# A mixture-of-experts tile whose two result blocks get a bank each, with both adds ahead of the next gathers

## The chip, the cores and the metric

One core of one Trainium2 chip runs the whole program. The metric is the device time of one execution in microseconds. The engines are named as in the profile: PE is TensorE (PEld its weight loads), DVE VectorE, ACT ScalarE, POOL GpSimd, SP SyncE, which here only issues DMAs.

## The reference

A block of a network on x of shape (4, 1024, 256): a modulated layer norm, a gated recurrence with a projection, and then a feed-forward layer with eight experts, of which each token uses two. Cut to what matters here:

```python
h = _layernorm(x) * (1 + cb) + sb
gate_scores = softmax(h @ Wg + bg)
topk_scores, topk_idx = jax.lax.top_k(gate_scores, 2)      # combine_w from these
for e in range(8):
    y = gelu(h @ W1[e] + b1[e]) @ W2[e] + b2[e]            # 256 -> 1024 -> 256
    output = output + y * combine_w[..., e:e + 1]
return x + gb * output
```

The reference computes each expert for every token; the kernel computes it for the tokens that chose it.

## The kernel before

The first stage (to about 290 us of the span) does norm, recurrence and projection in 8 groups of 512 tokens, stores x after the first residual into the output, and scatters the normed rows with their metadata (token number, weights, batch) to a list per expert in DRAM. The second stage, the experts' stage, is what the change touches. It runs over tiles of 256 rows of such a list: 36 tiles in the traced execution, 32 of them with two blocks of 128 rows ("full") and 4 with one ("half"). The first 7 are written out for experts 0 and 1, the rest are loops over a counted number of tiles for each expert, where waits compare with registers.

Each matrix is split into a high and a low part of fp32r, so a product takes three matmuls (high by high, high by low, low by high). For a full tile PE does, in program order:

- layer 1, chunk f = 0 to 7 of the hidden layer (`layer1`, 6 matmuls of 256 columns each, into `mm`); from f = 4 on each chunk first waits for `hidden_low`, that is for the DVE to have taken the low part `hl` of chunk f - 4 out of the same `mm`;
- layer 2, chunk f - 4 behind chunk f (`layer2`, 6 matmuls, three for each block of rows, both blocks into the one bank `yb[0]`); at f = 4 it also waits for `y_taken`, the DVE's emptying of `yb`;
- after chunk 4 of layer 2, `turn`: four transposes of the rows of the next tile (`xin`); then chunks 5, 6 and 7 of layer 2.

ACT makes the gelu twice (`hh` high part, `mm` full). In its program the DVE takes `hl` of the eight chunks, then `low_rows` (low part of the turned rows), waits for `gb_loaded`, and runs `columns`, which overwrites `xm` (the metadata of the rows) and so must come behind the gather that reads its indices from `xm`. Then comes `result`: add the bias `b2` to the whole `yb` (`ytmp`, L1520), and for each block copy its token numbers (`tokb`) and multiply by the weight and by the gathered row of gb (`ysb`, L1528), which raises `y_ready`. Behind it stands chunk 0 of the next tile.

POOL does the indirect DMAs of a tile. `add` adds a block's 128 rows `ysb` into the output rows in DRAM (L658, 128 KB). The second add waits until the first has landed (`y_sent0`), and the first add of the next tile until the second has (`y_sent1`), as two blocks may hold the same token. `gather` fetches the rows of gb for the next tile (L653, two DMAs of 128 rows into `gbr`); it needs `columns` (`meta_copied`), and both blocks of `ysb` made, since `gbr` is read for them. In the first tile of an expert POOL also splits a part of the next weights (L277) ahead of the adds, and in four of the first seven tiles it scatters rows (`send`, L616).

SP loads the rows of the tile after next's turn once `columns` and `turn` are done, and the weights.

Of the kernel before, what the change touches and what calls it, by code (L numbers as in the profile page):

```python
# [9 lines left out]
ALU = mybir.AluOpType  # L10
# [3 lines left out]
D = 256  # L14
# [3 lines left out]
NF = FF // 128  # L18
# [27 lines left out]
    "total_counted", "counts_ready", "gate_diff", "gate_sigmoid", "weights_ready", "pad_places", "pads_sent0",  # L46
    "pads_sent1", "few_ready", "pads_done", "meta_made", "meta_copied", "gb_loaded", "tick_pool", "tick_sp",
    "raw_loaded0", "raw_loaded1", "split_high1", "split_high2", "split_low1", "split_low2", "rows_loaded",
    "rows_turned", "rows_high", "rows_low", "layer1_done", "gelu_done", "hidden_low", "layer2_done", "y_taken",
    "y_ready", "y_sent0", "y_sent1", "dve_a", "dve_b", "dve_c", "dve_d", "act_own", "pool_own",  # L50
)

# [1 line left out]
def build(nc, x, rms, split, W_K, W_ugg, W_out, Wg, bg, W1, b1, W2, b2, c, wmod, out):  # L54
# [9 lines left out]
    with ExitStack() as ctx:  # L64
# [59 lines left out]
        yb = [ctx.enter_context(nc.psum_tensor(f"yb{i}", [128, 512], F32)) for i in range(2)]  # L124
# [12 lines left out]
        SH, SL = [None, None], [None, None]  # L137
# [38 lines left out]
        hl = sb(ctx, "hl", [128, NF, TE], F32R)  # L176
        hh = sb(ctx, "hh", [128, NF, TE], F32R)
        ysb = sb(ctx, "ysb", [128, 2, D])
        ytmp = sb(ctx, "ytmp", [128, 2, D])
# [20 lines left out]
        S = {name: ctx.enter_context(nc.semaphore("s_" + name)) for name in SEMAPHORES}  # L200
# [8 lines left out]
        def bc(ap, j):  # L209
            return ap.unsqueeze(1).to_broadcast([128, j, ap.shape[-1]])  # L210
# [296 lines left out]
        def pool_program(e):  # L507
# [140 lines left out]
            due, grow, to_registers = counter(e, "pool", ("y_ready", "meta_copied", "y_sent0", "y_sent1", "gb_loaded"))  # L648

            def gather():  # L650
                due("meta_copied", 1)
                for j in range(2):
                    e.indirect_dma_start(out=gbr[:, j, :], out_offset=None, in_=modd.rearrange("b (n d) -> (b n) d", d=D),  # L653
                                         in_offset=bass.IndirectOffsetOnAxis(ap=xm[:, j, 5:6].bitcast(I32), axis=0))\
                        .then_inc(S["gb_loaded"], 16)
# [6 lines left out]
            def add_first():  # L662
                due("y_ready", 1)
                due("y_sent0")
                due("y_sent1")
                add(0)

            def add_second():
                due("y_sent0", 16)
                add(1)  # L670
                grow("y_sent1", 16)
# [3 lines left out]
            for i in range(NE):  # L675
                if i == 0:
                    e.wait_ge(S["x2_stored0"], 16 * (NG // 2))
                    e.wait_ge(S["x2_stored1"], 16 * (NG // 2))
                if i in (2, 3):
                    send(g - 1, i - 2)  # L680
                if i in (4, 5):
                    send(g, i - 4)
                add_first()
                if i == 0:
                    ln2_modulate_half(0)
                    ln2_modulate_half(1)
                due("y_ready", 1)
                gather()
                add_second()

            e.wait_ge(S["pad_places"], 2)
            e.wait_ge(S["few_ready"], 1)
# [10 lines left out]
            for n in range(E):  # L703
                def tile(first, parts):
                    if first and n + 1 < E:
                        e.wait_ge(S["split_low1"], 4 * (n + 2))
                        e.wait_ge(S["split_low2"], 4 * (n + 1) + 1)
                        for q in range(5, 8):
                            split_low(e, n + 1, q)
                    add_first()  # L710
                    if parts == 2:
                        due("y_ready", 1)
                    gather()
                    if parts == 2:
                        add_second()
                    else:
                        grow("y_sent0", 16)

                if n:
                    tile(True, 2)  # L720
                more_tiles(e, ks, n, tile)
# [236 lines left out]
        def pe_program(e):  # L958
            due, grow, to_registers = counter(e, "pe", ("hidden_low", "y_taken", "rows_loaded", "rows_low"))
# [112 lines left out]
            def layer2(n, f, parts):  # L1072
                w2h, w2l = (t[n % 2][:, 2048:4096].rearrange("p (c n) -> p c n", c=NF) for t in (SH, SL))
                if f >= 4:
                    due("hidden_low", 1)
                for j in range(parts):
                    for t, (a, b) in enumerate(((hh, w2h), (hh, w2l), (hl, w2h))):
                        i = e.matmul(yb[0][:, j * D:(j + 1) * D], a[:, f, j * 128:(j + 1) * 128], b[:, f, :],  # L1078
                                     start=(f == 0 and j == 0 and t == 0), stop=(f == NF - 1 and t == 2),
                                     skip_group_check=True)  # L1080
                i.then_inc(S["layer2_done"], 1)

            e.wait_ge(S["const_made"], 6)
            e.wait_ge(S["vec_loaded"], 64)
# [46 lines left out]
            for i in range(NE):  # L1131
                n = early(i)
                if i == NE0:
                    split_done(e, 1)
                due("rows_low", 1)
                for f in range(NF):
                    if i == 0 and f < 4:
                        emptied, _ = KINDS[f]
                        e.wait_ge(S[emptied], 4 * NG)
                    layer1(n, f)  # L1140
                    if i == 0 and f == 1:
                        turn_h2_half(g - 1, 1)
                        project(g, 3)
                    if i == 0 and f == 3:
                        logits(g - 1)
                    if i == 0 and f == 4:
                        e.wait_ge(S["split_low2"], 4)
                        e.wait_ge(S["x2_ready"], NG)
                    if i == 1 and f == 1:
                        rank(g - 1)  # L1150
                    if i == 1 and f == 6:
                        turn_h2_half(g, 0)
                    if i == 2 and f == 0:
                        turn_h2_half(g, 1)
                    if i == 2 and f == 2:
                        logits(g)
                    if i == 3 and f == 0:
                        rank(g)
                    if f >= 4:
                        if f == 4 and i:  # L1160
                            due("y_taken", 1)
                        layer2(n, f - 4, 2)
                layer2(n, NF - 4, 2)
                turn()
                for f in range(NF - 3, NF):
                    layer2(n, f, 2)

            e.wait_ge(S["counts_ready"], 2)
            ks = counts_of(e)
# [1 line left out]
            for n in range(E):  # L1171
                if n:
                    split_done(e, n)

                def tile(first, parts):
                    due("rows_low", 1)
                    lag = 4 if parts == 2 else 6
                    for f in range(NF):
                        layer1(n, f)
                        if f == lag:  # L1180
                            due("y_taken", 1)
                        if f >= lag:
                            layer2(n, f - lag, parts)
                    layer2(n, NF - lag, parts)
                    turn()
                    for f in range(NF - lag + 1, NF):
                        layer2(n, f, parts)

                if n:
                    tile(True, 2)  # L1190
                more_tiles(e, ks, n, tile)

        def dve_program(e):
            due, grow, to_registers = counter(e, "dve", ("gelu_done", "rows_high", "layer2_done", "y_taken", "y_sent0", "y_sent1",
                                                         "rows_loaded", "gb_loaded", "dve_d"))
            def rsqrt(v, y, a):
                yield from lk(e, e.tensor_scalar(a.bitcast(I32), v.bitcast(I32), 1, None, ALU.logical_shift_right), "dve_a")
# [295 lines left out]
            def mark(ins):  # L1493
                ins.then_inc(S["dve_d"], 1)
# [21 lines left out]
                    mark(e.tensor_reduce(tokn[:, :], xm[:, :, 4].bitcast(I32).unsqueeze(2), AX, ALU.max))  # L1516

            def result(b2row, parts, fresh):
                due("layer2_done", NF)
                e.tensor_tensor(ytmp[:, 0:parts, :], yb[0][:, 0:parts * D].rearrange("p (j d) -> p j d", j=parts),  # L1520
                                bc(b2row, parts), ALU.add).then_inc(S["y_taken"], 1)
                due("y_taken", 1)
                for j in range(parts):
                    if not fresh:
                        due("y_sent1" if j else "y_sent0", 16)
                    mark(e.tensor_reduce(tokb[:, j:j + 1], tokn[:, j:j + 1].unsqueeze(2), AX, ALU.max))
                    due("dve_d", 1)
                    e.scalar_tensor_tensor(ysb[:, j, :], ytmp[:, j, :], wB[:, j:j + 1], gbr[:, j, :],  # L1528
                                           ALU.mult, ALU.mult).then_inc(S["y_ready"], 1)
# [131 lines left out]
```

## Time and profile before

| | |
|---|---|
| runs (3) | 734.96 to 737.47 us, median 737.08 us |
| the profiled execution, its own time | 735.85 us |
| its span in the trace | 734.0 us |
| PE busy | 694.3 us, 95% of the span |
| DVE, ACT, POOL busy | 502.6, 420.5, 400.0 us |
| mean granted clock of TensorE | 0.981 |
| the experts' stage | from about 290 us to the end |

The span is what the trace covers; the execution's own time has 1.85 us more around it. A busy PE says that matmuls were under way, not that they ran at the engine's peak. Idle time of an engine that others don't wait for costs nothing.

### The profile page before, as it was taken

The page shows a single profiled execution, that of the slowest core. Times are in us where ns is not written, and L with a number is a line of the kernel's source. Part 1 is how long each engine was busy: PE and PEld are TensorE (multiplying, and loading weights), DVE is VectorE, ACT ScalarE, POOL GpSimd, SP SyncE. Part 2 cuts the span into 40 slices and gives each one's busy share as a digit, 9 for nine tenths or more (in the row PEclk, how much of TensorE's full clock was granted, in tenths as well). Part 3 has the DMA queues.
Part 4 walks back from the last instruction along what each step waited for, and adds up shares of the span by engine and source line. Part 5 has one row for each costly group of instructions (what it writes and reads, how often), then busy time and mean ns, then how long its engine had stood idle before and what let it go on. Part 6 is the DMA issues. An engine that isn't in the chain of part 4 may idle for free.

```text
span 734.0 us, 16194 instructions
## 1 busy us (share of the span) xinstructions
PE 694.3 (95%) x4856; PEld 641.4 (87%) x4856; DVE 502.6 (68%) x1751; ACT 420.5 (57%) x1058; POOL 400.0 (55%) x317
## 2 busy tenths in 40 slices
PE   5799999999999999999699999999999999999992
PEld 2578888888888889899699999999999999999992
DVE  5879779997978787778455565466775565565551
ACT  4555656556464656657345565565666566566560
POOL 1165536796757468458634363445755364464443
PEclk9799999999999999999899999999999999999996
DMA  8371011302202423365633633675643645443433
GB/s 308 103 239 46 13 59 58 103 31 87 82 8 88 137 82 103 98 143 114 149 69 61 135 62 63 125 181 138 175 74 65 152 97 127 75 66 65 73 67 45
DMA packets 50603, 72.77 MB, mean 99 GB/s; under 512 B 5968, under 2 KB 42396, under 8 KB 50528
## 3 DMA queue, kind: packets, MB, share of 16 engines
q0 software_dynamic: 16480, 27.28, 20.3%
q1 hardware_dynamic: 34048, 44.60, 19.2%
q8 instruction: 34, 0.56, 0.3%
q14 instruction: 41, 0.34, 0.1%
HBM read 48.85 MB, written 23.01 MB: 98 GB/s over the span
## 4 chain that ended last, share of the span: by engine, by line
PE 78%; DVE 7%; DMA 6%; issue 5%; POOL 2%; ACT 1%; SPq 0%; DVEq 0%; POOLq 0%; ACTq 0%
PE yb L1078 23%; PE mm L973 21%; PE mm L1068 20%; PE yb L998 7%; DMA gbr<-mod_rows,xm 2%; PE tp L1059 2%; PE tp L1032 2%; DMA out_x<-ysb,tokb 1%; DVE ytmp L1520 1%; PE tp L988 1%; DMA x2b<-in_L_ffn_b 1%; POOL gbr L653 1%; DVE ysb L1528 1%; PE tp L1009 1%; DMA h2all<-in_L_wmod 1%
## 5 line engine op out<-in xcount | busy, mean ns | idle before, releaser
L905 ACT ACTIVATE hh<-mm,vT 128x256 fp32r<-128x256 f32 (+1 forms) x288 | 135.6, 471 | 140.0 <-PE mm L1068 135.9
L658 POOL DMA_INDIRECT out_x<-ysb,tokb x68 | 110.2, 1620 | 174.8 <-DVE ysb L1528 136.8
L1499 DVE TENSOR_TENSOR hl<-mm,hh 128x256 fp32r<-128x256 f32 (+1 forms) x288 | 116.1, 406 | 100.9 <-ACT mm L906 92.1
L1068 PE MATMUL mm<-fh,SH 128*128 128x256 f32 x576 | 164.6, 286 | 11.6 <-DVE hl L1499 11.5
L1068 PE MATMUL mm<-fh,SL 128*128 128x256 f32 x576 | 161.5, 280 | 0.0
L1068 PE MATMUL mm<-fl,SH 128*128 128x256 f32 x576 | 161.5, 280 | 0.0
L1078 PE MATMUL yb<-SH,hh 128*128 128x256 f32 x544 | 156.1, 287 | 0.0
L1078 PE MATMUL yb<-SL,hh 128*128 128x256 f32 x544 | 152.8, 281 | 0.0
L1078 PE MATMUL yb<-SH,hl 128*128 128x256 f32 x544 | 152.8, 281 | 0.0
L906 ACT ACTIVATE mm<-mm,vT 128x256 f32<-128x256 f32 (+1 forms) x288 | 126.8, 440 | 0.0
L1068 PEld LDWEIGHTS mm<-fh,SH 128*128 128x128 f32 x576 | 109.7, 190 | 14.6 <-DVE hl L1499 14.2
L1068 PEld LDWEIGHTS mm<-fl,SH 128*128 128x128 f32 x576 | 109.7, 191 | 0.0
L1068 PEld LDWEIGHTS mm<-fh,SL 128*128 128x128 f32 x576 | 109.5, 190 | 0.0
L973 PE MATMUL mm<-xh,WH 128*128 128x512 f32 x256 | 107.7, 421 | 1.4 <-DVE xl L1256 1.4
L1078 PEld LDWEIGHTS yb<-SH,hh 128*128 128x128 f32 x544 | 103.5, 190 | 0.0
L1078 PEld LDWEIGHTS yb<-SL,hh 128*128 128x128 f32 x544 | 103.4, 190 | 0.0
L1078 PEld LDWEIGHTS yb<-SH,hl 128*128 128x128 f32 x544 | 103.3, 190 | 0.0
L973 PE MATMUL mm<-xh,WL 128*128 128x512 f32 x256 | 101.5, 396 | 0.0
L973 PE MATMUL mm<-xl,WH 128*128 128x512 f32 x256 | 101.5, 396 | 0.0
L653 POOL DMA_INDIRECT gbr<-mod_rows,xm x74 | 76.0, 1028 | 22.7 <-issue 21.9
L616 POOL DMA_INDIRECT disp_x<-h2all,pos x64 | 62.8, 980 | 20.1 <-issue 17.6
L998 PE MATMUL yb<-wog,og 128*128 128x256 f32 x256 | 60.4, 379 | 0.0
(226 smaller groups left out, 1160.4 us busy)
## 6 DMA issues: line engine op xcount, KB each, us to landing
xin<-disp_x SPq DMA_DIRECT2D x74, 132.0 KB
wraw<-in_L_ffn_W SPq DMA_DIRECT2D x8, 1024.0 KB, 6.0
h2all<-in_L_ffn_W SPq DMA_DIRECT2D x8, 1024.0 KB, 5.6
xb<-in_L_attn_x SPq DMA_DIRECT2D x8, 512.0 KB, 4.2
out_x<-x2b SPq DMA_DIRECT2D x8, 512.0 KB, 4.4
mb<-mod_rows SPq DMA_DIRECT2D x3, 768.0 KB, 6.2
wraw<-in_L_attn_W_ugg SPq DMA_DIRECT2D x1, 1536.0 KB, 11.4
gbr<-mod_rows,xm POOLq DMA_INDIRECT x74, 3.8
```

The source lines that it names most:

```text
L616: e.indirect_dma_start(out=Xd, out_offset=bass.IndirectOffsetOnAxis(ap=p[:, j:j + 1], axis=0), in_=h2all[:, j, :], in_offset=None).then_in ...
L653: e.indirect_dma_start(out=gbr[:, j, :], out_offset=None, in_=modd.rearrange("b (n d) -> (b n) d", d=D), in_offset=bass.IndirectOffsetOnAx ...
L658: e.indirect_dma_start(out=out_rows, out_offset=bass.IndirectOffsetOnAxis(ap=tokb[:, j:j + 1], axis=0), in_=ysb[:, j, :], in_offset=None, ...
L905: e.activation(hh[:, f, c_], mm[f % 4][:, c_], ACT.Gelu_apprx_tanh, bias=bias)
L906: e.activation(mm[f % 4][:, c_], mm[f % 4][:, c_], ACT.Gelu_apprx_tanh, bias=bias)\
L973: i = e.matmul(mm[q][:, :], a[:, k, c0:c0 + 128], b[g % 2][:, k, :], start=(k == 0 and t == 0), stop=(k == 1 and t == 2))
L998: i = e.matmul(yb[j // 2][:, (j % 2) * D:(j % 2 + 1) * D], og[:, n % 2, j * 128:(j + 1) * 128], wog[(g // 2) % 2][:, hc, :], start=(hc == ...
L1032: i = e.matmul(o[:, j * E:(j + 1) * E], h2T[:, k, j * 128:(j + 1) * 128], wg[:, k, :], start=(k == 0), stop=(k == 1))
L1059: i = e.transpose(rowsT[:, k, j * 128:(j + 1) * 128], xin[:, j, k * 128:(k + 1) * 128], ident[:, :])
L1068: i = e.matmul(mm[f % 4][:, 0:TE], a[:, k, f * 128:(f + 1) * 128], b[:, k, :], start=(k == 0 and t == 0), stop=(k == 1 and t == 2))
L1078: i = e.matmul(yb[0][:, j * D:(j + 1) * D], a[:, f, j * 128:(j + 1) * 128], b[:, f, :], start=(f == 0 and j == 0 and t == 0), stop=(f == N ...
L1499: e.tensor_tensor(hl[:, f, w_], mm[f % 4][:, w_], hh[:, f, w_].bitcast(F32), ALU.subtract)\
```

## The change

There are three edits. The blocks of a tile write to `yb[0]` and `yb[1]`, each with its own accumulation group. The last three chunks of layer 2 are issued block by block (`layer2_end`): nine matmuls for block 0, then nine for block 1, with a new semaphore `block_done` between them; `result` on the DVE takes block 0 after `block_done` and block 1 after all chunks, each with its own bias add of 256 columns. On POOL, `add_second` stands ahead of `gather`, in the written-out tiles (where the second half of the last group's modulation, L605 and L606, now also stands behind it) and in the loops.

```diff
@@ pool_program, the written-out tiles
                 add_first()
+                due("y_ready", 1)
+                add_second()
                 if i == 0:
                     ln2_modulate_half(0)
                     ln2_modulate_half(1)
-                due("y_ready", 1)
                 gather()
-                add_second()
@@ pool_program, the loops
                     add_first()
                     if parts == 2:
                         due("y_ready", 1)
-                    gather()
-                    if parts == 2:
                         add_second()
                     else:
                         grow("y_sent0", 16)
+                    gather()
@@ pe_program
+            def layer2_end(n, first, parts):
+                w2h, w2l = (t[n % 2][:, 2048:4096].rearrange("p (c n) -> p c n", c=NF) for t in (SH, SL))
+                for j in range(parts):
+                    for f in range(first, NF):
+                        if j == 0 and f >= 4:
+                            due("hidden_low", 1)
+                        for t, (a, b) in enumerate(((hh, w2h), (hh, w2l), (hl, w2h))):
+                            i = e.matmul(yb[j][:, 0:D], a[:, f, j * 128:(j + 1) * 128], b[:, f, :],
+                                         start=False, stop=(f == NF - 1 and t == 2))
+                        if j == parts - 1:
+                            i.then_inc(S["layer2_done"], 1)
+                    if j == 0 and parts == 2:
+                        i.then_inc(S["block_done"], 1)
...
                 turn()
-                for f in range(NF - 3, NF):
-                    layer2(n, f, 2)
+                layer2_end(n, NF - 3, 2)
@@ dve_program
             def result(b2row, parts, fresh):
-                due("layer2_done", NF)
-                e.tensor_tensor(ytmp[:, 0:parts, :], yb[0][:, 0:parts * D].rearrange("p (j d) -> p j d", j=parts),
-                                bc(b2row, parts), ALU.add).then_inc(S["y_taken"], 1)
-                due("y_taken", 1)
                 for j in range(parts):
+                    if j == 0 and parts == 2:
+                        due("block_done", 1)
+                    else:
+                        due("layer2_done", NF)
+                    i = e.tensor_tensor(ytmp[:, j, :], yb[j][:, 0:D], b2row, ALU.add)
+                    if j == parts - 1:
+                        i.then_inc(S["y_taken"], 1)
+                        due("y_taken", 1)
+                    else:
+                        mark(i)
+                        due("dve_d", 1)
                     if not fresh:
                         due("y_sent1" if j else "y_sent0", 16)
```

In POOL's program, a full tile in a loop reads before as follows (`out_x<-ysb` is an add, `gbr<-mod_rows` a gather; the brackets name the semaphores that the instruction, or the one issued with it, waits for):

```order
L658 DMA out_x<-ysb,tokb 4096x256 [waits s_y_ready,s_y_sent0,s_y_sent1]
L316 REGISTER_ALU
L316 REGISTER_ALU [waits s_y_ready]
L653 DMA gbr<-mod_rows,xm 128x256 [waits s_meta_copied]
L653 DMA gbr<-mod_rows,xm 128x256
L316 REGISTER_ALU
L658 DMA out_x<-ysb,tokb 4096x256 [waits s_y_sent0]
```

The same place after the change:

```order
L658 DMA out_x<-ysb,tokb 4096x256 [waits s_y_ready,s_y_sent0,s_y_sent1]
L316 REGISTER_ALU
L316 REGISTER_ALU [waits s_y_ready]
L658 DMA out_x<-ysb,tokb 4096x256 [waits s_y_sent0]
L316 ISA
L653 DMA gbr<-mod_rows,xm 128x256 [waits s_meta_copied]
L653 DMA gbr<-mod_rows,xm 128x256
```

The wait for `y_sent0` moved from behind the two gathers to ahead of them.

On the DVE, the end of a full tile in a loop before:

```order
L316 REGISTER_ALU [waits s_gb_loaded]
L1265 TENSOR_REDUCE xm<-xin 128x16 [waits s_rows_loaded]
L316 REGISTER_ALU
L1520 TENSOR_TENSOR ytmp<-yb,x2b 128x512 [waits s_layer2_done]
L316 REGISTER_ALU
L316 REGISTER_ALU [waits s_y_taken]
L1526 TENSOR_REDUCE tokb<-tokn 128x1 [waits s_y_sent0]
```

And after the change, to the same instruction of block 1:

```order
L316 REGISTER_ALU [waits s_gb_loaded]
L1276 TENSOR_REDUCE xm<-xin 128x16 [waits s_rows_loaded]
L316 REGISTER_ALU
L1535 TENSOR_TENSOR ytmp<-yb,x2b 128x256 [waits s_block_done]
L316 REGISTER_ALU
L316 REGISTER_ALU [waits s_dve_d]
L1544 TENSOR_REDUCE tokb<-tokn 128x1 [waits s_y_sent0]
L316 REGISTER_ALU
L1546 SCALAR_TENSOR_TENSOR ysb<-ytmp,wB,gbr 128x256 [waits s_dve_d]
L316 REGISTER_ALU
L1535 TENSOR_TENSOR ytmp<-yb,x2b 128x256 [waits s_layer2_done]
```

The one bias add of 512 columns became two of 256, each ahead of its own block; the wait for the gathers (`gb_loaded`) stands ahead of `columns` and of both blocks, as it did.

## Rows read from the trace of the kernel before

**Rows 1.** The page, part 1: busy us (share of the span), instructions, by engine.
```profile
PE 694.3 (95%) x4856; PEld 641.4 (87%) x4856; DVE 502.6 (68%) x1751; ACT 420.5 (57%) x1058; POOL 400.0 (55%) x317
```

**Rows 2.** Waits, whole span: waiter, line, releaser: us in total, times, longest.
```profile
POOL out_x L658 <- DMA out_x<-ysb,tokb: 16.9, 10, 3.1
...
PE mm L1068 <- DVE hl L1499: 11.5, 10, 5.6
...
DVE xm L1265 <- DMA gbr<-mod_rows,xm: 7.2, 5, 2.1
```

**Rows 3.** The chain that ended last, a full tile: start us, us, what.
```profile
602.42 2.15 PE yb L1078 x18
604.57 3.61 PE mm L1068 x30
...
614.38 2.15 PE yb L1078 x18
```

**Rows 4.** DVE timeline, end of that tile: start, us, line, operation [idle before].
```profile
603.70 0.16 DVE L1265 TENSOR_REDUCE xm<-xin 128x16 f32<-128x16 f32 x1
604.61 0.69 DVE L1520 TENSOR_TENSOR ytmp<-yb,x2b 128x512 f32<-128x512 f32 x1 [0.75 <-PE yb L1078]
...
606.20 0.48 DVE L1528 SCALAR_TENSOR_TENSOR ysb<-ytmp,wB,gbr 128x256 f32<-128x256 f32 x1
606.73 0.42 DVE L1499 TENSOR_TENSOR hl<-mm,hh 128x256 fp32r<-128x256 f32 x1
```

**Rows 5.** POOL timeline, 589 to 620 us (the add at 595.61 is a half tile's).
```profile
589.02 0.98 POOL L653 DMA_INDIRECT gbr<-mod_rows,xm  x1 [0.30 <-issue]
...
595.61 1.58 POOL L658 DMA_INDIRECT out_x<-ysb,tokb  x1 [3.31 <-issue]
...
607.13 1.63 POOL L658 DMA_INDIRECT out_x<-ysb,tokb  x1 [1.57 <-DVE ysb L1528]
...
610.34 0.96 POOL L653 DMA_INDIRECT gbr<-mod_rows,xm  x1 [0.30 <-issue]
611.71 1.61 POOL L658 DMA_INDIRECT out_x<-ysb,tokb  x1 [0.41 <-issue]
619.10 1.57 POOL L658 DMA_INDIRECT out_x<-ysb,tokb  x1 [5.78 <-DVE ysb L1528]
```

**Rows 6.** Line L658 (the adds, 68 DMAs): from issue to landing.
```profile
DMA to landing us min/median/max: 3.8/3.9/5.2
```

**Rows 7.** Line L653 (the gathers, 74 DMAs): from issue to landing.
```profile
DMA to landing us min/median/max: 3.0/3.8/4.7
```

**Rows 8.** DVE timeline, end of the half tile at 593 us.
```profile
593.25 0.17 DVE L1265 TENSOR_REDUCE xm<-xin 128x16 f32<-128x16 f32 x1 [1.67 <-DMA gbr<-mod_rows,xm]
593.35 0.42 DVE L1520 TENSOR_TENSOR ytmp<-yb,x2b 128x256 f32<-128x256 f32 x1
```

**Rows 9.** POOL timeline over the experts' stage: adds, and one gather (tile 0's).
```profile
302.76 1.64 POOL L658 DMA_INDIRECT out_x<-ysb,tokb  x1 [9.21 <-DVE ysb L1528]
...
310.01 1.01 POOL L653 DMA_INDIRECT gbr<-mod_rows,xm  x1
...
317.36 1.58 POOL L658 DMA_INDIRECT out_x<-ysb,tokb  x1 [3.14 <-DVE ysb L1528]
...
355.15 1.61 POOL L658 DMA_INDIRECT out_x<-ysb,tokb  x1 [0.30 <-issue]
...
373.62 1.79 POOL L658 DMA_INDIRECT out_x<-ysb,tokb  x1 [4.88 <-DVE ysb L1528]
...
399.63 1.58 POOL L658 DMA_INDIRECT out_x<-ysb,tokb  x1 [7.75 <-DVE ysb L1528]
...
722.98 1.57 POOL L658 DMA_INDIRECT out_x<-ysb,tokb  x1 [5.58 <-DVE ysb L1528]
...
727.54 1.61 POOL L658 DMA_INDIRECT out_x<-ysb,tokb  x1 [0.39 <-issue]
```

**Rows 10.** Windows: PE, PEld, DVE, ACT, POOL busy (count), PEclk, DMA share, GB/s.
```profile
361.00:365.00 4.00, 3.96 (x20) 3.96 (x21) 3.11 (x18) 0.81 (x2) 2.81 (x2) 0.55 0.32 45
```

More of the change, by code:

```diff
@@ L48 @@
     "raw_loaded0", "raw_loaded1", "split_high1", "split_high2", "split_low1", "split_low2", "rows_loaded",
-    "rows_turned", "rows_high", "rows_low", "layer1_done", "gelu_done", "hidden_low", "layer2_done", "y_taken",
+    "rows_turned", "rows_high", "rows_low", "layer1_done", "gelu_done", "hidden_low", "layer2_done", "block_done", "y_taken",
     "y_ready", "y_sent0", "y_sent1", "dve_a", "dve_b", "dve_c", "dve_d", "act_own", "pool_own",
@@ L1077, in layer2 @@
                     for t, (a, b) in enumerate(((hh, w2h), (hh, w2l), (hl, w2h))):
-                        i = e.matmul(yb[0][:, j * D:(j + 1) * D], a[:, f, j * 128:(j + 1) * 128], b[:, f, :],
-                                     start=(f == 0 and j == 0 and t == 0), stop=(f == NF - 1 and t == 2),
-                                     skip_group_check=True)
+                        i = e.matmul(yb[j][:, 0:D], a[:, f, j * 128:(j + 1) * 128], b[:, f, :],
+                                     start=(f == 0 and t == 0), stop=(f == NF - 1 and t == 2))
                 i.then_inc(S["layer2_done"], 1)
+            def layer2_end(n, first, parts):
[5 more added lines that the diff above has]
+                        for t, (a, b) in enumerate(((hh, w2h), (hh, w2l), (hl, w2h))):
+                            i = e.matmul(yb[j][:, 0:D], a[:, f, j * 128:(j + 1) * 128], b[:, f, :],
+                                         start=False, stop=(f == NF - 1 and t == 2))
[3 more added lines that the diff above has]
+                        i.then_inc(S["block_done"], 1)
             e.wait_ge(S["const_made"], 6)
@@ L1185, in tile @@
                     turn()
-                    for f in range(NF - lag + 1, NF):
-                        layer2(n, f, parts)
+                    layer2_end(n, NF - lag + 1, parts)
                 if n:
@@ L1193, in dve_program @@
         def dve_program(e):
-            due, grow, to_registers = counter(e, "dve", ("gelu_done", "rows_high", "layer2_done", "y_taken", "y_sent0", "y_sent1",
+            due, grow, to_registers = counter(e, "dve", ("gelu_done", "rows_high", "layer2_done", "block_done", "y_taken", "y_sent0", "y_sent1",
                                                          "rows_loaded", "gb_loaded", "dve_d"))
```

## The prediction

> **What bounds the kernel now.** I read the busy times first: PE is busy for 95% of the span [rows 1], so work off PE matters only where PE waits for it, and at the end. The waits come next: in the whole experts' stage PE's first matmul of a chunk waits for the DVE's `hl` for 11.5 us, of which one wait is 5.6 us [rows 2] (it stands behind a load of the biases that the change doesn't touch). That leaves about 6 us that a quicker end of a tile could win back. The chain then shows what a full tile takes: the last 18 matmuls of layer 2 begin at 602.42 and again at 614.38, so 11.96 us a tile, in which 96 matmuls go at about 0.12 us each [rows 3].
>
> Now the work beside PE. The DVE's `result` begins when layer 2 ends, and chunk 0's `hl` stands behind it, at 606.73 to 607.15 [rows 4]. PE needs that for chunk 4, 24 matmuls or 2.9 us behind the end of layer 2 at 604.57, so at 607.45 [rows 3]. This is nearly a tie: `result` has at most 0.3 us to spare.
>
> The other thing to see is a ring that goes through POOL, the DMA queue and the DVE. `columns` may not run before the gathers have landed, and `result` stands behind `columns`; the next tile's adds need `result`, and the gathers stand behind an add. Before the change, the second gather starts 3.21 us after the first add (610.34 against 607.13) [rows 5], lands 3.8 us later [rows 7], so 7.0 us after the first add. In a full tile `columns` then runs when PE is near the end of layer 2 (603.70) [rows 4], 3.4 us ahead of the add at 607.13 [rows 5]; of a period of 11.97 us between adds (607.13 to 619.10) that leaves 12.0 - 3.4 - 7.0 = 1.5 us of slack. Only ahead of half tiles, where PE needs less, does the ring bind already: five waits of `columns` for the gather [rows 2].
>
> **The change part by part.** *Bank for each block, and the last chunks block by block.* The number of matmuls is the same. Nine of them (1.08 us) now lie behind block 0, so its bias add may begin about 1.1 us earlier; it is an add of 256 columns, 0.42 us as in a half tile [rows 8] against 0.69 for 512 columns [rows 4]. Behind the end of layer 2 there then remain 0.42 + 0.15 + 0.48 and the waits between, 1.2 us in place of 2.1. The second bias add and a wait cost the DVE some 0.25 us, hidden by the nine matmuls; without that cover they would come to 0.25 us a tile. The low part of chunk 7 is needed six matmuls (0.7 us) earlier. PE's waits for `hl` are all at layer 1's line [rows 2], so layer 2 has cover there of a size that I don't know; if it were gone, PE would lose up to 0.7 us in a tile, which the slack that PE gets below would swallow. Taken alone, these edits bring the adds 1.0 us forward and are worth at most the 6 us of waits.
>
> *The second add ahead of the gathers.* This is the expensive part. The second add waits for the first to land. Before, the gathers were issued in that time: first add to second add is 4.58 us [rows 5], and it is the landing of 3.9 [rows 6] with about 0.7 us until POOL goes on, not the gathers, that makes it so long (POOL idles 0.41 ahead of the second add where 0.30 is the plain gap [rows 5], and in ten tiles it plainly waits [rows 2]). So the add doesn't move forward, and what stood in its shadow moves behind it. Queued behind the waiting add are two gathers, and behind these in the ring `gb_loaded`, `columns`, `result`, and chunk 0's `hl`, for which PE waits at chunk 4; also the load of the next rows on SP, which needs `columns`, but isn't used until `turn` at the end of a tile.
>
> The new ring, from first add to first add of the next tile:
>
> - first add to second add: 4.58 as in the row; ten of the 32 pairs waited longer [rows 2], so I take 4.7. Bounds: 4.5 (landing 3.8) and 5.9 (landing 5.2) [rows 6].
> - second add to second gather: 3.2, as it is from first add to second gather now [rows 5].
> - second gather to the next first add, when `columns` waits for it: 595.61 - 589.02 = 6.59 [rows 5]. That tile's result is one block with the 256-column add [rows 8], so it is just the path that block 0 will have. It holds a landing of about 4.1 (589.02 to 593.2); the median is 3.8 [rows 7], so I take 6.4. Bounds: 5.5 (landing 3.0) and 7.2 (landing 4.7).
>
> The sum is 14.3 us, between 13.2 and 16.3, against PE's 11.96. The ring becomes the bound of every tile that follows a full one, and PE waits about 2.3 us in each. POOL's other work of a tile (the scatters of four written-out tiles, the weight split in an expert's first) now begins when the second gather is issued, 4.7 + 3.2 + 1.0 = 8.9 us into the ring; the 5.4 us that are left hide it, and what it takes beyond them would come on top.
>
> What the Trainium skill says to this: its page "DMA: Bandwidth & Descriptors", section "Rules for kernel authors", wants a DMA issued early and its semaphore waited for late, which speaks against this order; the row of 4.58 us shows that very overlap at work before. In the section "Anatomy of one DMA" the same page fits a DMA of this path as 2.0 us and the bytes at 436 GB/s, an estimate of 2.3 us for 128 KB, where the row has 3.9; with 2.3 the ring would be 12.7 and the total about 766 us.
>
> *The sum.* The loops have 28 intervals between first adds, from 399.63 to 722.98 [rows 9], 323.35 us; 4 follow a half tile and take about 11.3 each (595.61 to 607.13 is one, 11.52 [rows 5]), so 24 follow a full tile and take 278 us. At 14.3 they take 343: **+65**. After a half tile the ring has no second add (3.2 + 6.4 is under PE's time), and PE's next tile ends its block 0 about 1 us earlier, less a little: 4 x -0.7 = **-3**.
>
> The seven written-out tiles: tile 0 goes from 302.76 to its gather at 310.01, 7.25 us; now the second add is 4.6 behind the first, and the modulation and the gathers follow as before: 4.6 + 7.25 + 1.3 + 6.4 = 19.6 in place of 14.6 (302.76 to 317.36), **+5**. Three tiles to 355.15: 42.9 in place of 37.8, **+5**. The next one holds the load of the biases (18.5 us, to 373.62); PE decides there, and block 0 comes 1 us earlier: **-1**. Two more to 399.63: 14.3 and 14.5 in place of 26.0, **+3** [rows 9].
>
> Start: the first add comes **-1**. End: from the last first add at 722.98 to the second at 727.54 [rows 9], then its landing (3.9) and 2.6 more to the span's end at 734.0. Now two idle gathers of the last tile stand last: second add + 3.2 + 3.8 + 2.6, **+3**.
>
> Total: 65 - 3 + 5 + 5 - 1 + 3 - 1 + 3 = **+76**. On the profiled execution's 735.85 us this gives **812 us**; the median of the runs is 1.2 us above that execution, which changes nothing here.
>
> PE's clock may fall in the waits. After the 5.6 us wait the granted clock was 0.55 over 361 to 365 us [rows 10], so part of it at 1.2 of 2.4 GHz; four microseconds at that are worth 1.8. From a gather's landing PE needs 2 us (593.25 to the chunk's start in that half tile, by its DVE steps), 1 for the second block and 72 matmuls with the transposes, 9.1: 12.1, and with the lost 1.8 it is 13.9, still under 14.3. So the ring covers it.
>
> **The rivals.**
>
> *The add's landing shrinks when no gather follows it at once.* For it: gathers of the same size land in 3.0 at best [rows 7]. Against it: the second adds, behind which nothing is issued for microseconds, are in the same 68, whose least is 3.8 [rows 6]. With 3.0 the ring is 13.5 and the total falls by 0.8 x 29 = 23, to 789. The page's 2.3 us would be the extreme of this, and I give that 3 in 100.
>
> *The landings grow.* Loads of weights and rows share the DMA engines; 5.2 has been seen [rows 6]. In every tile that would be 15.5, +1.2 x 29: 848.
>
> *Faster.* The gathers' delay stays hidden, and the earlier block 0 wins back PE's waits: 736 - 6 - 1 = 729. It decides at a ring of 11.96, that is at 2.35 us from first to second add; an add occupies POOL alone for 1.6 [rows 5], so its landing would have to be over about when its issue is. No add in the rows does that.
>
> *The change does nothing on balance.* With 2.5 us from add to add the ring and PE would tie. This lies between the former and the first, and has as little for it.
>
> **How the numbers follow.** The forecast (ring of 13.6 to 15.0, so 812 with 29 x 0.7 = 20 to either side and a few us for the written-out tiles) has 0.84; a ring shorter than that, by quick landings, 0.06; a longer one, or PE's clock costing more than its slack, 0.07; no change 0.01; faster 0.02. The range for 8 in 10 is 787 to 836. A change under 0.3%, about 2 us, could not be told from none. Faster 0.02, same 0.01, slower 0.97.
>
> **What the changed profile would show.** First adds 14.3 us apart in loops of full tiles, 4.5 to 4.8 from first to second add with POOL waiting for the DMA in nearly all of 32 full tiles, second gathers 3.2 behind the second add; `columns` waiting for the gather in nearly every tile, some 2 us each; PE waiting for `hl` about 2.3 us a tile, 65 to 75 us in all; PE's busy share near 87%. Block 0's bias add of 0.42 us beginning before layer 2 ends would be seen only in tiles behind a half one. I am wrong if adds follow each other within 3 us, or if `columns` doesn't wait.

## The result

The changed kernel takes 835.1 us (median of 10 runs, 831.46 to 837.31) against 736.32 us before (10 runs, 734.53 to 737.82): 1.134 of the time before, 95% interval 1.132 to 1.136. The profiled execution took 836.52 us with a span of 834.8, so the loss, span against span, is 100.8 us. 76 us were forecast (812 us). The time lies in the range, 1 us from its upper end.

In the page of the changed kernel, part 1 (busy us, share of the span, instructions) answers to [rows 1]:

```profile
PE 725.0 (87%) x4856; PEld 668.4 (80%) x4856; DVE 509.1 (61%) x1783; ACT 421.3 (50%) x1058; POOL 400.2 (48%) x317
```

Part 4 of that page, the shares of the chain that ended last by engine:

```profile
PE 34%; DMA 32%; issue 12%; POOL 9%; DVE 9%; ACT 2%; POOLq 1%; DVEq 0%; SPq 0%; ACTq 0%
```

PE does the same 4856 matmuls, but its share falls from 95% to 87%, and only a third of the time that sets the end still goes through it. DMA, POOL and `issue` (time in which an engine waited for nothing that the profile shows) hold more than half. The waits of the changed kernel (waiter, line, releaser: us in total, times, longest) answer to [rows 2]:

```profile
POOL out_x L658 <- DMA out_x<-ysb,tokb: 118.0, 31, 7.3
...
DVE xm L1276 <- DMA gbr<-mod_rows,xm: 88.9, 30, 6.4
...
PE mm L1067 <- DVE hl L1510: 74.6, 29, 9.4
```

These are the three waits of the forecast: POOL waits for an add to land 31 times (there are 32 full tiles), `columns` for the gathers in 30 tiles, and PE for `hl` 74.6 us in place of 11.5. PE's busy time also grew, by 30.7 us for the same matmuls: part of them ran at a lower granted clock (the mean over 415 to 822 us is 0.93, where the loops had 1.00 before).

One ring on POOL's timeline of the changed kernel (start us, us, what, [idle before <- releaser]), which answers to [rows 5]; below it a ring with a long pair, a half tile with what comes behind it, and the end:

```profile
764.68 1.61 POOL L658 DMA_INDIRECT out_x<-ysb,tokb  x1 [5.23 <-issue]
769.36 1.57 POOL L658 DMA_INDIRECT out_x<-ysb,tokb  x1 [3.07 <-DMA out_x<-ysb,tokb]
771.23 1.00 POOL L653 DMA_INDIRECT gbr<-mod_rows,xm  x1 [0.30 <-issue]
772.54 0.99 POOL L653 DMA_INDIRECT gbr<-mod_rows,xm  x1 [0.30 <-issue]
778.18 1.62 POOL L658 DMA_INDIRECT out_x<-ysb,tokb  x1 [4.65 <-issue]
...
501.11 1.61 POOL L658 DMA_INDIRECT out_x<-ysb,tokb  x1 [5.07 <-issue]
507.74 1.57 POOL L658 DMA_INDIRECT out_x<-ysb,tokb  x1 [5.02 <-DMA out_x<-ysb,tokb]
...
517.68 1.61 POOL L658 DMA_INDIRECT out_x<-ysb,tokb  x1 [5.76 <-DVE ysb L1546]
...
446.24 1.63 POOL L658 DMA_INDIRECT out_x<-ysb,tokb  x1 [5.22 <-issue]
...
458.54 1.63 POOL L658 DMA_INDIRECT out_x<-ysb,tokb  x1 [2.36 <-issue]
...
822.36 1.61 POOL L658 DMA_INDIRECT out_x<-ysb,tokb  x1 [5.06 <-issue]
827.05 1.56 POOL L658 DMA_INDIRECT out_x<-ysb,tokb  x1 [3.08 <-DMA out_x<-ysb,tokb]
...
830.22 0.99 POOL L653 DMA_INDIRECT gbr<-mod_rows,xm  x1 [0.31 <-issue]
```

In the first ring the second add stands 4.68 us behind the first (such a stretch, from first to second add, is called a pair below), the second gather 3.18 behind that, and the next first add 5.64 behind the gather: 13.5 us, the shortest of the 24 in the loops. (The second add idles 3.07 us for a landing; before it idled 0.41, because the gathers were issued in that time.) The chain of the same ring (start us, us, what) shows that nothing else decides it:

```profile
764.68 3.86 DMA out_x<-ysb,tokb
...
769.36 0.96 POOL out_x L658
...
771.23 1.00 POOL gbr L653
...
772.54 3.16 DMA gbr<-mod_rows,xm
...
775.92 0.43 DVE ytmp L1535
...
776.65 0.50 DVE ysb L1546
...
778.18 3.69 DMA out_x<-ysb,tokb
```

No row of PE stands in it: the landing of the first add (3.86), the issues on POOL, the landing of the second gather (3.16), block 0's result on the DVE, and then the next add.

### The profile page after: what moved, and what is told of

Its sections match the earlier page's. It is cut to its first block, busy times and chain, and to the rows that moved or that the text cites. A ratio compares the mean times of both kernels' runs of the same rounds, so it can differ in the third digit from the quotient of the medians.

```text
span 834.8 us, 16278 instructions
## 1 busy us (share of the span) xinstructions
PE 725.0 (87%) x4856; PEld 668.4 (80%) x4856; DVE 509.1 (61%) x1783; ACT 421.3 (50%) x1058; POOL 400.2 (48%) x317
## 4 chain that ended last, share of the span: by engine, by line
PE 34%; DMA 32%; issue 12%; POOL 9%; DVE 9%; ACT 2%; POOLq 1%; DVEq 0%; SPq 0%; ACTq 0%
PE mm L972 18%; DMA out_x<-ysb,tokb 16%; DMA gbr<-mod_rows,xm 14%; PE yb L997 6%; POOL gbr L653 4%; POOL out_x L658 4%; PE mm L1067 3%; PE yb L1077 3%; DVE ytmp L1535 2%; DVE ysb L1546 2%; PE tp L1031 1%; PE tp L987 1%; DMA x2b<-in_L_ffn_b 1%; DVE tokb L1544 1%; PE tp L1008 1%
## 5 line engine op out<-in xcount | busy, mean ns | idle before, releaser
L658 POOL DMA_INDIRECT out_x<-ysb,tokb x68 | 110.2, 1620 | 277.4 <-DMA out_x<-ysb,tokb 118.0
L1067 PE MATMUL mm<-fh,SH 128*128 128x256 f32 x576 | 174.3, 303 | 74.7 <-DVE hl L1510 74.6
L1067 PEld LDWEIGHTS mm<-fh,SH 128*128 128x128 f32 x576 | 117.6, 204 | 80.8 <-DVE hl L1510 80.7
L1067 PE MATMUL mm<-fl,SH 128*128 128x256 f32 x576 | 169.0, 293 | 0.0
L1067 PEld LDWEIGHTS mm<-fl,SH 128*128 128x128 f32 x576 | 118.0, 205 | 0.0
L1067 PEld LDWEIGHTS mm<-fh,SL 128*128 128x128 f32 x576 | 117.3, 204 | 0.0
L1077 PE MATMUL yb<-SH,hl 128*128 128x256 f32 x332 | 97.6, 294 | 0.0
L1077 PE MATMUL yb<-SL,hh 128*128 128x256 f32 x332 | 97.6, 294 | 0.0
L653 POOL DMA_INDIRECT gbr<-mod_rows,xm x74 | 76.5, 1033 | 22.4 <-issue 21.6
L616 POOL DMA_INDIRECT disp_x<-h2all,pos x64 | 62.5, 976 | 20.1 <-issue 17.5
L1077 PEld LDWEIGHTS yb<-SH,hh 128*128 128x128 f32 x332 | 68.1, 205 | 0.0
L1077 PEld LDWEIGHTS yb<-SL,hh 128*128 128x128 f32 x332 | 67.7, 204 | 0.0
L1077 PEld LDWEIGHTS yb<-SH,hl 128*128 128x128 f32 x332 | 67.4, 203 | 0.0
```

What stands on the lines that cost most here:

```text
L616: e.indirect_dma_start(out=Xd, out_offset=bass.IndirectOffsetOnAxis(ap=p[:, j:j + 1], axis=0), in_=h2all[:, j, :], in_offset=None).then_in ...
L658: e.indirect_dma_start(out=out_rows, out_offset=bass.IndirectOffsetOnAxis(ap=tokb[:, j:j + 1], axis=0), in_=ysb[:, j, :], in_offset=None, ...
L1067: i = e.matmul(mm[f % 4][:, 0:TE], a[:, k, f * 128:(f + 1) * 128], b[:, k, :], start=(k == 0 and t == 0), stop=(k == 1 and t == 2))
L1077: i = e.matmul(yb[j][:, 0:D], a[:, f, j * 128:(j + 1) * 128], b[:, f, :], start=(f == 0 and t == 0), stop=(f == NF - 1 and t == 2))
```

## The experiments

**Which part loses the time?** The change has two halves: the banks and the order of layer 2 (the block edits), and POOL's order. Each was run alone. First the block edits with POOL's order of before:

```
-                due("y_ready", 1)
-                add_second()
                 if i == 0:
...
+                due("y_ready", 1)
                 gather()
+                add_second()
...
+                    gather()
+                    if parts == 2:
                         add_second()
...
-                    gather()
```

> The changed kernel with POOL's order of before (gathers between the two adds). Theory (the order alone makes the loss, and the earlier block 0 wins back what PE waited for at the end of tiles): 729 us, first to second add 4.6 us, columns hardly waiting for gathers, PE's waits for hl down from 11.5 us to about 6 (the load of the biases). Rival (the second bias add, the extra semaphore and the earlier need of the last low parts cost time on PE): 738 us or more, with PE waiting for hl in layer 2. A second rival (the two banks and the block order make the loss): near 835.

Measured: 734.42 us (12 runs), 0.998 of before (0.997 to 0.9995), with before at 735.44. Then POOL's new order put into the kernel of before, the rest left as it was:

```
                 add_first()
+                due("y_ready", 1)
+                add_second()
...
                 gather()
-                add_second()
```

> The kernel before with nothing changed but POOL's order (both adds ahead of the gathers). Theory: the whole loss is here, and some more than in the changed kernel, since the bias add of 512 columns (0.69 in place of 0.42 us) now stands in the ring: 29 intervals of 0.27 us more, 843 us. Rival (the loss needs the block-wise edits): 736 us.

Measured: 845.04 us (4 runs), 1.151 of before (1.147 to 1.155). So the whole loss, and 10 us more, lies in POOL's order; the block edits are worth some 10 us in that order and about 1 us in the old one, where 729 us was expected. The 843 expected for POOL's order alone came near for another reason than 0.27 us a ring. By the first adds in the two traces (spans 842.4 and 834.8, 7.6 us apart) the 24 rings behind full tiles have the same mean, 14.92 us without the block edits and 14.96 with them. 4.4 us lie behind the four half tiles (52.5 against 48.1) and 3.7 ahead of the loops. Why the block edits bring so little in the old order is seen on the DVE's timeline of the kernel with the block edits alone, at the end of a full tile (answers to [rows 4]):

```profile
614.55 0.69 DVE L1273 TENSOR_TENSOR fl<-tp,fh 128x512 fp32r<-128x512 f32 x1 [1.16 <-ACT fh L833]
615.16 0.16 DVE L1277 TENSOR_REDUCE xm<-xin 128x16 f32<-128x16 f32 x1
615.24 0.41 DVE L1536 TENSOR_TENSOR ytmp<-yb,x2b 128x256 f32<-128x256 f32 x1
...
616.36 0.42 DVE L1536 TENSOR_TENSOR ytmp<-yb,x2b 128x256 f32<-128x256 f32 x1
...
617.72 0.42 DVE L1511 TENSOR_TENSOR hl<-mm,hh 128x256 fp32r<-128x256 f32 x1
```

PE begins the next tile's layer 1 at 615.87, which is the end of layer 2. Block 0's bias add could begin 1.1 us ahead of that, but it stands behind the low part of the next tile's rows (`fl`) and `columns` and begins 0.63 ahead; block 1 then begins 0.49 behind the end of layer 2, and `hl` 1.85 behind it. Before it was 2.16 (604.57 [rows 3] to 606.73 [rows 4]). The gain is 0.3 us in this tile, not 0.9. PE's waits for `hl`, without the one behind the load of the biases, fell only from 5.9 us (11.5 - 5.6 [rows 2]) to 5.1 (9.4 - 4.3).

**Is it the wait for the landing?** Here the second block is added into a tensor of its own, so the second add needs no wait, while POOL's order stays that of the change:

```
-                e.indirect_dma_start(out=out_rows, out_offset=bass.IndirectOffsetOnAxis(ap=tokb[:, j:j + 1], axis=0),
+                e.indirect_dma_start(out=own_rows if j else out_rows, out_offset=bass.IndirectOffsetOnAxis(ap=tokb[:, j:j + 1], axis=0),
...
             def add_second():
-                due("y_sent0", 16)
+                grow("y_sent0", 16)
```

> The changed kernel, in which the second block of a tile is added into a tensor of its own (which gets a copy of the rows after the first residual in the first stage), so that the second add need not wait for the first; the output then lacks the second blocks. POOL's order stays: both adds, then the gathers. Theory (the wait for a landing that stands ahead of the gathers makes the loss, not their place behind a second issue): first to second add 1.9 us, ring 1.9 + 3.2 + 6.4 = 11.5 us, under PE's 11.96; 736 us, give or take 4 for the copy's stores. Rival (the gathers' later place, 1.9 us, is itself enough to make them late): 750 us or more, with columns waiting for gathers in most tiles.

Measured: 742.83 us (4 runs), 1.009 of before (1.006 to 1.011; before 736.09). POOL's timeline in it:

```profile
637.81 1.62 POOL L662 DMA_INDIRECT out_x<-ysb,tokb  x1 [5.84 <-issue]
639.74 1.57 POOL L662 DMA_INDIRECT own_rows<-ysb,tokb  x1 [0.30 <-issue]
641.62 1.01 POOL L657 DMA_INDIRECT gbr<-mod_rows,xm  x1 [0.30 <-issue]
642.93 0.99 POOL L657 DMA_INDIRECT gbr<-mod_rows,xm  x1 [0.30 <-issue]
650.75 1.61 POOL L662 DMA_INDIRECT out_x<-ysb,tokb  x1 [6.83 <-issue]
```

The same four DMAs in the same order, but the pair takes 1.93 us in place of 4.68, the tile 12.94 here, and POOL has 6.83 us to spare. 835.1 - 742.8 = 92 us of the loss are the wait for a landing inside a chain of issues, not the order as such. The expectation of 736 was missed by some 7 us. The first add came at 305.17 in place of 302.24, behind a first stage that also stores a copy; and the gathers are still 1.9 us later than before, which shows ahead of the four half tiles (PE waits 2.30, 1.26, 1.17 and 2.26 us there, where it had 0.86, 0.51, 0.46 and 0.33). That is 3 and 5 us.

The Trainium skill's page "DMA: Bandwidth & Descriptors", section "Rules for kernel authors", wants, for an overlap, a DMA issued early and waited for late; these 92 us agree. The same section of the Trainium skill has an accumulating DMA wait for the semaphore of an earlier one on the same bytes; no run here shows an add that was lost, and taking that wait away over the same rows wasn't tried.

**Why 14.96 us and not 14.3?** In the changed kernel 14 of the 24 pairs of the loops take 4.5 to 4.8 us; nine take 5.7 to 6.7. Ahead of each of the nine SP had issued a load of weights 0.5 to 1.2 us earlier, as in SP's timeline of the changed kernel (`xin` are the next rows; the add is that of 501.11):

```profile
499.29 1.29 SPq L425 DMA_DIRECT2D xin<-disp_x  x2
500.63 0.42 SPq L351 DMA_DIRECT2D h2all<-in_L_ffn_W  x1
```

The loads of experts 2 to 7 were cut to an eighth of their columns, in the changed kernel and, as a control, in the kernel of before:

```
+                w = 1024 if n < 2 else 128
-                e.dma_start(raw[:, 0:2048].rearrange("p (c n) -> p c n", c=2),
-                            W1[n].rearrange("(c p) n -> p c n", p=128)).then_inc(S[f"raw_loaded{n % 2}"], 16)
+                e.dma_start(raw[:, 0:2048].rearrange("p (c n) -> p c n", c=2)[:, :, 0:w],
+                            W1[n].rearrange("(c p) n -> p c n", p=128)[:, :, 0:w]).then_inc(S[f"raw_loaded{n % 2}"], 16)
...
+                w = D if n < 2 else 32
```

> The changed kernel, in which the weight loads of experts 2 to 7 fetch an eighth of the columns (so it computes with partly stale weights). In the changed kernel first to second add is about 4.7 us in most tiles and 5.7 to 6.7 in the nine loop tiles in which SP issued such a load some 0.5 to 1.2 us ahead of the first add. Theory (the load in the queue makes that add land late, and the ring passes it on): these nine fall to 4.7, as do tiles 0 and 1 in part, and the time falls by 14 to 19 us to about 817 us. Rival (the long landings come from the adds themselves, from the row loads or from PE's clock): the long pairs stay and so does the time, 835 us.

> The kernel before, in which the weight loads of experts 2 to 7 fetch an eighth of the columns (so it computes with partly stale weights). Control for the same cut in the changed kernel, which took 16 us off. Theory (in the order of before an add that lands late behind such a load lies beside the gathers and PE's work): first to second add falls to 4.6 us in the tiles where it was 5.1 to 6.2, and the time stays within 2 us of 735. Rival (the loads cost time by themselves, in either order): 725 us or less.

Measured: 818.89 us for the changed kernel (4 runs; 1.112, 1.110 to 1.115), 16 us less; 736.53 for the kernel of before (12 runs; 1.000, 0.999 to 1.001), whose 24 pairs in the loops fell from a mean of 4.88 us to 4.72. POOL's timeline of the changed kernel with small loads, at the pair which the load of 500.63 had lengthened:

```profile
495.59 1.61 POOL L660 DMA_INDIRECT out_x<-ysb,tokb  x1 [5.09 <-issue]
500.22 1.57 POOL L660 DMA_INDIRECT out_x<-ysb,tokb  x1 [3.02 <-DMA out_x<-ysb,tokb]
```

It takes 4.63 in place of 6.63, and the 24 pairs have a mean of 4.80 in place of 5.33. So a large load issued just ahead of an add makes it land late. In the old order late landings cost nothing, since the gathers are issued before POOL waits: with the block edits alone the 24 pairs have a mean of 5.30 us, as long as here, and that kernel takes 734.4 us. In the ring each one is passed on.

**Gathers first of all.** If what hurts is the gathers behind a landing, they could go ahead of both adds:

```
-                add_first()
-                due("y_ready", 1)
-                add_second()
+                due("y_ready", 2)
...
                 gather()
+                add_first()
+                add_second()
```

> The changed kernel with the gathers ahead of both adds: they wait for both blocks of the result, then for no DMA. Theory (the ring only binds where an add's landing lies in it): the second gather is issued 1.3 us behind the first, the adds begin 2.6 us later than in the kernel with the gathers between, which costs nothing until the last tile: 731 us, no wait of columns for gathers even ahead of half tiles. Rival (the adds, now last, become the bound through the next tile's first add, which waits for the second to land): 745 us or more, with POOL's waits for the DMA in most tiles.

Measured: 779.06 us (5 runs), 1.059 of before (1.057 to 1.061). The 731 us expected fell, and the rival named beside it held. The chain of this kernel, one tile of it:

```profile
702.00 3.87 DMA out_x<-ysb,tokb
...
706.69 4.14 DMA out_x<-ysb,tokb
...
710.86 0.17 DVE tokb L1543
711.05 0.50 DVE ysb L1545
...
713.86 0.98 POOL gbr L653
...
715.15 3.81 DMA out_x<-ysb,tokb
```

Now the gathers wait for both blocks' results, and block 1's result may be written only when the second add of the tile before has landed. So both landings lie in one ring: 702.00 to 715.15 is 13.2 us, above PE's 11.96. The ring is closed by a buffer that comes free late, not by an issue.

**A version that beats both.** The largest single wait of PE in the experts' stage, 5.6 us in the kernel of before [rows 2] and 4.3 with the block edits alone, is behind the load of the biases of experts 1 to 7. With the block edits and POOL's old order, that load was issued two tiles earlier:

```
                 if i == 3:
                     load_w2(2)
+                if i == 4:
...
+                    e.dma_start(b2b[:, 1:E, :].rearrange("p e d -> p (e d)"),
...
-            e.dma_start(b2b[:, 1:E, :].rearrange("p e d -> p (e d)"),
```

> The kernel with the block-wise edits alone, in which also the load of the biases of experts 1 to 7 is issued two tiles earlier, when its place in the tile buffers is already free. In that kernel PE waits 4.3 us for it at 356 us and then runs at half clock for some 4 us. Theory (nothing else is late there): both go, 6 us, 728 us. Rival (the load, earlier, collides with the scatters of rows or the adds, or the next thing is late at once): 732 to 735 us.

Measured: 727.9 us (6 runs), 0.989 of before (0.986 to 0.992). PE's wait in it, for the whole experts' stage:

```profile
PE mm L1069 <- DVE hl L1512: 5.0, 8, 1.2
```

9.4 us with the block edits alone, 5.0 here, and none longer than 1.2. Of the 6.5 us between the two times 4.4 are this wait; over the 20 us around it (352 to 372) the granted clock was 0.83 with the block edits alone and is 1.00 here.

## Why the prediction was right, and where it was off

*The mechanism held.* POOL's order makes a ring of two landings, the ring and not PE sets the pace, and the two gathers behind the waiting add are what is late next. The two runs with half of the change each, and the one with rows of its own, show it. The sizes were off by 24.8 us, span against span, and it was luck that the time stayed in the range: it is 0.9 us inside, and without the two terms that were off the other way (-2.2 and -1.6) it would have been outside:

| part, first add to first add | forecast | measured | off by |
|---|---|---|---|
| start | -1 | -0.5 | +0.5 |
| tile 0 | 19.6 | 19.9 | +0.3 |
| three written-out tiles | 42.9 | 47.7 | +4.8 |
| tile with the bias load | 17.5 | 18.9 | +1.4 |
| two more | 28.8 | 26.6 | -2.2 |
| 24 in the loops, behind full tiles | 343 | 359.0 | +16 |
| 4 behind half tiles | 42.5 | 48.1 | +5.6 |
| end | +3 | +1.4 | -1.6 |

*The ring, 14.3 us forecast, is 14.96 in the mean of 24.* Second add to second gather is 3.2 in nearly all, as forecast; second gather to the next first add has a mean of 6.37 (6.4). **First add to second add was mis-sized: 5.33 in place of 4.7.** The difference, 0.63 x 24, is 15 us, and 14 of them stand in the nine pairs behind a load of weights. The trace of before already held late landings: the same 24 pairs have a mean of 4.88 us there, not 4.7, with seven above 5.0. (Of the ten waits [rows 2] nine are those of second adds; the tenth, 3.1 us at 421.74, is a half tile's only add.) The longest pair in a loop before takes 6.19 us:

```profile
502.17 1.62 POOL L658 DMA_INDIRECT out_x<-ysb,tokb  x1 [1.31 <-DVE ysb L1528]
...
508.36 1.61 POOL L658 DMA_INDIRECT out_x<-ysb,tokb  x1 [2.02 <-DMA out_x<-ysb,tokb]
```

A load had been issued at 500.93. The nine pairs behind loads had a mean of 5.27 us before, with the load 1.2 to 2.2 us ahead of the first add; here they have 6.26, with the load 0.5 to 1.2 us ahead. That the nearer load is what makes the landing later was not run by itself. Line L658 (the adds) in the changed kernel:

```profile
DMA to landing us min/median/max: 3.7/3.9/8.1
```

The median is that of [rows 6], the longest was 5.2 there. The rival of shorter landings fell (the least landing of an add is 3.7 us). With it fell the total of 766 us by the fit in the Trainium skill's page "DMA: Bandwidth & Descriptors", section "Anatomy of one DMA" (an estimate of 2.3 us a DMA). The rival of growing landings named the loads but put them into every tile at 5.2 us (its sum makes 847, not 848); they stand in about one tile in three, at more.

One long pair, 5.99 us at 807.13, has no load ahead of it, and the run with small loads shows it again (6.03). It is no late landing: the chain of the changed kernel has the add landed after 3.83 us, and then 1.89 us on POOL in which no instruction shows, where the ring at 764.68 has 0.56:

```profile
807.13 3.83 DMA out_x<-ysb,tokb
...
811.00 1.89 issue
```

What POOL did in that time stays open.

*After half tiles, -3 us forecast, +2.8 measured* (45.3 before). "PE's next tile ends its block 0 about 1 us earlier" fits (with POOL's order alone the four took 52.5 us, 1.1 more each), but it left out PE's clock. A half tile has half the work, so the wait behind it can be longer, and PE came out of it at a lower clock. The chain of the changed kernel behind the half tile at 446 us, where PE had waited 5.15 us:

```profile
445.88 1.65 PE mm L1067 x6
447.53 1.28 PE yb L1077 x6
448.81 1.28 PE mm L1067 x6
450.09 0.83 PE yb L1077 x6
450.92 0.71 PE mm L1067 x6
```

24 matmuls take 5.04 us here, where 24 at 0.12 take 2.88. The windows say the same (PE, PEld, DVE, ACT, POOL busy (count), PEclk, DMA share, GB/s); the second row is two full tiles, whose waits (2.44 and 2.30 us) left the clock at 1.00:

```profile
445.00:452.00 7.00, 6.12 (x35) 6.12 (x36) 6.88 (x23) 2.97 (x7) 4.23 (x3) 0.63 0.41 77
...
736.00:764.00 28.00, 24.21 (x206) 23.61 (x204) 12.52 (x43) 15.33 (x39) 10.37 (x8) 1.00 0.30 49
```

Behind a half tile there is one add and no second landing, so PE itself is the bound (12.3 us) and the 2.2 us lost are paid. It happened in three of the four, behind waits of 4.16 to 5.15 us; the fourth, behind 2.32 us, kept its clock and took 11.25. The length of the wait alone doesn't settle it: behind a full tile's wait of 2.13 us (to 487.38) the granted clock was 0.55 over the next 3.6 us. In full tiles "the ring covers it" held: of 24 rings 10 had a mean granted clock of 0.79 to 0.90, and their last part (gather to first add) is 6.4 us on average, against 6.3 in the 14 others.

*The written-out tiles* went wrong by the same term in part. Tile 0's pair takes 6.28 us with a load of weights issued 0.9 us ahead of it, and 4.73 with a small load; its 19.9 us agree with the forecast only because the rest was 1.4 shorter. Tile 1's pair takes 8.89 us with a load issued 0.6 us behind its first add, and 6.62 with a small one: 2.3 us are the load's, the other 1.9 above 4.7 stay open. In the tile with the bias load PE decided, as the prediction had it; its pair of 7.44 us, with that load issued 0.8 us ahead, lay beside. The chain runs from the load through PE to the next add:

```profile
369.00 6.75 DMA x2b<-in_L_ffn_b
...
376.25 1.65 PE mm L1067 x6
```

Behind it 24 matmuls took 5.49 us, in place of 4.67 before, with a granted clock of 0.50 (1.2 of 2.4 GHz) from 376 to 380 us. So block 0 was not 1 us earlier there; the tile took 0.5 us more than before. The pairs of the two tiles behind it are as forecast, and the rest is shorter.

*End.* From the last first add to the end of the span it is 12.4 us, 11.0 before. From the second gather's issue at 830.22 only 4.6 us remain, less than the 3.8 and 2.6 that I had added up.

*The block edits* were given up to 6 us alone and brought about 1. In POOL's new order they do more, 845.0 without them and 835.1 with them, but behind half tiles and ahead of the loops, not in the rings behind full tiles.

## What to carry to other kernels

On an in-order engine that issues DMAs, look at what stands behind an issue that waits for a landing: here 3 us of idle time cost nothing while two gathers were issued in it, and 3 us a tile, with every late landing on top, once they stood behind it. Price such a ring with the landings that it will see, the slow ones behind large loads included, because a median, or a mean taken where slack absorbed them, hides what they cost. Before an operand is handed over in halves, check that the engine which takes the first half is free at that moment.

## What the runs showed of the hardware

- An accumulating indirect DMA of 128 KB lands 3.7 to 3.9 us after its issue as a rule, and POOL's next issue comes 0.7 to 0.8 later; with a load of weights issued 0.5 to 1.2 us ahead of it the pair took 5.7 to 6.7 us, and 4.63 in place of 6.63 at one place with an eighth of the load.
- Late landings change nothing where only the second add waits for them: in POOL's old order 736.5 us with small loads and 736.1 with full ones.
- Late landings are also seen without a large load: with the weights' loads cut, three pairs of the written-out tiles stay 1.3 to 2.1 us above 4.7 (6.62 and 6.04 in tiles 1 and 3, whose first adds landed after 5.83 and 5.28 us, and 6.82 beside the bias load). For the bias load the cause is at hand, for the other two it stays open.
- Waits cost PE twice: 63 us more of waiting, and 30.7 us more of busy time for the same matmuls. In the loops the lower clock reached the end time behind half tiles; in the rings behind full tiles it was covered.
